# Mamba scan on one core: ScalarE's parts in another order in the first and last chunk, and other scan units whose product with B comes from GpSimd

## Chip, cores, metric

One core of a Trainium2 chip runs the whole kernel. The metric is device time in microseconds, the median over runs of the same program; lower is better. Engines: PE is TensorE, DVE is VectorE, ACT is ScalarE, POOL is GpSimd, SP issues the DMAs.

## What is computed

A tensor of 4 sequences x 1024 tokens x 256 passes through four residual blocks: Mamba, feed-forward with experts, linear attention, the same feed-forward again. Only the Mamba block is touched by this case:

```python
rn = resid * rsqrt(mean(resid * resid, -1) + EPS) * norm_w      # resid: layernorm of x
skip, x_in = rn @ skip_w.T, rn @ in_w.T                          # E = 512 channels
conv = conv_b + sum(xp[:, k:k + L, :] * conv_w[:, k] for k in range(4))
x = silu(conv)
delta = softplus(x @ wd1.T @ wd2.T + wd2_b)
A, Bm, Cm = -exp(A_log), x @ wB.T, x @ wC.T                      # N = 16 states
def step(h, inp):                                                # over the tokens
    d_l, b_l, c_l, x_l = inp
    h = exp(d_l[:, :, None] * A) * h + (d_l * x_l)[:, :, None] * b_l[:, None, :]
    return h, einsum('ben,bn->be', h, c_l)
y = (ys + x * W_D) * silu(skip)
out = resid + y @ out_w.T
```

## The kernel before

The residual stream (4096 tokens) stays in SBUF. The function `mamba` works in 8 chunks of 512 tokens, two to a sequence: an even chunk starts from state 0, an odd one from the state that the chunk before left (`carry`). A chunk has two passes over 256 channels each (two partition blocks), and a pass has 16 units, one for each state n. So there are 32 units in a chunk and 256 in all, numbered M. "Unit 6" below is unit 6 of its chunk, and a pool unit is one whose product with B is made by GpSimd.

For a unit M the engines do this:

- ScalarE: `decay`, two activations dA = exp(delta * A) of 128x512 into a ring of `A_RING` = 3 PSUM banks (line 796). A dA can be written when the scan three places before it is done.
- The product of delta*x with the row of B (128x1024). VectorE makes it (`mult`, line 950) from a PSUM bank `psB` into which TensorE spreads the row (`spread_B`, line 524; one bank, so it waits for VectorE's product before). In pool units GpSimd makes it (line 363) from a row that SP brings by DMA into a ring of two; GpSimd does it three units ahead (`AHEAD`), right behind output M - 3.
- VectorE: two scans (line 967), one for each partition block, then on to the next unit. Its order is: product of M + 1 if that isn't a pool unit, scan (M, 0), the chunk's gate product if it has one in this slot, scan (M, 1).
- GpSimd: the product with C (128x1024, line 396), in odd units of even chunks a copy of the last column (line 400), and the delta*x products (line 352) of the next chunk.
- TensorE: `nsum`, 8 transposing matmuls that add the unit into y (line 543), two units behind. U, where products, states and outputs live, is a ring of 6 units.

Beside this, each slot of a chunk holds parts of the next chunk's head (normalising, turning, in-projection, convolution by matmuls with `taps`, Silu, low-rank delta, B and C rows) and of the last chunk's tail (gate, back, out). Which part stands in which slot is written out by hand in `PE_AT`, `ACT_AT`, `DVE_AT` and `POOL_AT`; the key "first" replaces slots in chunk 0 and "late" adds parts in the last chunk, where statistics of the first tokens that the next block asks for are made. `BEHIND` says for which chunk a part works. Every engine runs its list strictly in order: in slot M ScalarE makes dA of unit M + 1 and then its parts, so a part that waits for TensorE holds up all later dA. Silu lives in another table set than Exp and Ln, so ScalarE loads a table before and after it. In chunk 0 the Silu of the gate (`silu_g`) runs directly behind the Silu of chunk 1's convolution (`silu_x`, slot 13), between the same two loads; in every other chunk it has slot 2.

`ON_POOL` names the pool units per pass: (2, 4, 7, 9, 12, 14) and (3, 7, 11, 14) in even chunks, (2, 4, 6, 9, 11, 13, 15) and (2, 5, 8, 11, 14) in odd ones; the first pass of chunk 0 has its own five.

Of the kernel before, what the change touches and what calls it, by code (L numbers as in the profile page):

```python
# [18 lines left out]
CHUNKS = TOKENS // CHUNK  # L19
TILES = CHUNK // P  # L20
KD = D // P
E, N, R, TAPS = 512, 16, 128, 4
# [38 lines left out]
PASSES = 2  # L61
PE_E = KE // PASSES
UNITS = PASSES * N
ALL_UNITS = CHUNKS * UNITS


def mamba(nc, res, dram, shared, norms):
# [7 lines left out]

    WARM = 4
    U_RING, C_RING, A_RING, B_RING = 6, 8, 3, 2
    FIRST_POOL, AHEAD = (3, 7, 10, 12, 15), 3
    ON_POOL = ((2, 4, 7, 9, 12, 14), (3, 7, 11, 14), (2, 4, 6, 9, 11, 13, 15), (2, 5, 8, 11, 14))
    ctx = ExitStack()  # L80
    with ctx:
        def sb(name, shape, dt=FP32):
# [40 lines left out]
        def blocks(quarter):  # L123
# [57 lines left out]
                          for d, name in ((0, "turn0"), (0, "turn1"), (2, "query"))] + [(29, "back1", CHUNKS - 1)]}  # L181
# [6 lines left out]
                  "late": [(0, "sum", 8), (1, "square", 8), (2, "sum", 9), (3, "square", 9), (7, "norm", 8),  # L188
                           (8, "sum", 10), (9, "turn0", 8), (9, "turn1", 8), (10, "norm", 9), (11, "query", 8),
                           (12, "turn0", 9), (12, "turn1", 9), (14, "query", 9), (16, "square", 10), (18, "sum", 11),  # L190
                           (19, "square", 11), (20, "norm", 10), (21, "high0", 0), (22, "turn0", 10),
# [10 lines left out]
        def parts_of(at, M):  # L202

            c, i = divmod(M, UNITS)
            slots = at["first"] if c == 0 and i in at["first"] else at
            chunks = [(name, c + BEHIND.get(name, 1)) for name in slots.get(i, ())]
            late = [(name, k) for slot, name, k in at["late"] if c == CHUNKS - 1 and slot == i]
            chunks = [(name, k) for name, k in chunks if 0 <= k < CHUNKS and (name, k) != ("back1", CHUNKS - 1)]
            return chunks + late
# [24 lines left out]
        def wait_freed(eng, name, k):  # L234
            b, i = PLACE[name, k]
            eng.wait_ge(free[b], i + 1)
# [16 lines left out]
            c, q, p, n = place(M)  # L253
            return UNITS // 2 * (c // 2) + (N * p + n) // 2 + 1

        pool_units = [M for M in range(ALL_UNITS) if M % N in (ON_POOL[M // N % (2 * PASSES)] if M >= N else FIRST_POOL)]
        BEFORE = [len([m for m in pool_units if m < M]) for M in range(ALL_UNITS)]

        def pair(p):
# [368 lines left out]
        def _(act):  # L628
# [153 lines left out]
            def silu_gate(k):  # L782

                for t in range(TILES):
                    wait_freed(act, f"sk{t}", k)
                g = gate[k % 2][:, :, :]
                nc.scalar.activation(g, g, ACT.Silu).then_inc(gate_ready, 1)

            def decay(s):

                c, q, p, n = place(s // PE_E)
                e = PE_E * p + s % PE_E
                if n == 0:
                    wait_freed(act, f"dt{e}", c)
                need(act, scan_done, s - A_RING + 1)
                nc.scalar.activation(dA[:, s % A_RING, :], delta[q][:, e, :], ACT.Exp,  # L796
                                     scale=negA[:, e, n:n + 1]).then_inc(dA_ready, 1)
# [37 lines left out]
            for M in range(ALL_UNITS):  # L835
                if M == 0:
                    part("dl2", 0)
                ahead = M + 2 if M < 2 else M + 1
                if M != 2 and ahead < ALL_UNITS:
                    decay(PE_E * ahead)  # L840
                    decay(PE_E * ahead + 1)
                if M == 0:
                    part("sk3", 0)
                elif M == 1:
                    part("dt3", 0)
                elif M == 3:
                    part("dl3", 0)
                elif M in (5, 8):
                    part("double", M // 8)
                for name, k in parts_of(ACT_AT, M):  # L850
                    if name[:4] == "silu" and (name, k) != ("silu_g", 0):
                        (silu_x if name == "silu_x" else silu_gate)(k)
                        if (name, k) == ("silu_x", 1):
                            silu_gate(0)
                        nc.scalar.preload_act_table_set(EXP_LN_SET)
                    elif name[:4] == "silu":
                        continue
                    else:
                        part(name, k)
            for name in ("high2", "high3"):  # L860
# [1391 lines left out]
def program(nc, dram, out):  # L2252


    with ExitStack() as ctx:
        def sb(name, shape, dt=FP32):
            return ctx.enter_context(nc.sbuf_tensor(name, shape, dt))

        res = sb("res", [P, TOKENS // P, D])
        shared, norms = Shared(nc, sb), Norms(sb)  # L2260
        mamba(nc, res, dram, shared, norms)
        between = Between(nc, sb)
        ffn(nc, res, dram, "f", shared, between, norms, True)
        attention(nc, res, dram, norms, shared, between)
        ffn(nc, res, dram, "g", shared, between, norms, False, out)
# [49 lines left out]
```

## Time and profile before

| | us |
|---|---|
| median of three runs | 1789.19 (1787.57 to 1790.89) |
| profiled execution, its own time | 1791.06 |
| its span, first to last instruction | 1789.3 |
| Mamba stage, up to VectorE's last scan | about 852 |

The profile is of one execution. Busy time of an engine is the sum of its instructions; where an instruction was held up, the row names the idle time before it and the engine that ended it, in brackets. A row with x2 or x4 merges instructions that follow each other, and its time runs from the first start to the last end. Ends overlap the next start by about 0.1 us on VectorE.

### The profile page before, as it was taken

The page shows a single profiled execution, that of the slowest core. Times are in us where ns is not written, and L with a number is a line of the kernel's source. Part 1 is how long each engine was busy: PE and PEld are TensorE (multiplying, and loading weights), DVE is VectorE, ACT ScalarE, POOL GpSimd, SP SyncE. Part 2 cuts the span into 40 slices and gives each one's busy share as a digit, 9 for nine tenths or more (in the row PEclk, how much of TensorE's full clock was granted, in tenths as well). Part 3 has the DMA queues.
Part 4 walks back from the last instruction along what each step waited for, and adds up shares of the span by engine and source line. Part 5 has one row for each costly group of instructions (what it writes and reads, how often), then busy time and mean ns, then how long its engine had stood idle before and what let it go on. Part 6 is the DMA issues. An engine that isn't in the chain of part 4 may idle for free. (4 is left out here: it accounts for less than half of the span.)

```text
span 1789.3 us, 26479 instructions
## 1 busy us (share of the span) xinstructions
PE 1686.4 (94%) x9294; PEld 1330.9 (74%) x9294; DVE 1453.3 (81%) x2301; ACT 1068.6 (60%) x1872; POOL 1063.4 (59%) x668
## 2 busy tenths in 40 slices
PE   8989999899999999877999999999999999999999
PEld 3556666666766666566888888888899788888888
DVE  6899999999999999999877777775366876666665
ACT  7887887878887886878443444433444444344442
POOL 3899999999999998999722222221445322222220
PEclk9999999999999999989999999999999999999999
DMA  6323433343433334362011111121000021111111
GB/s 214 107 94 111 120 112 114 105 127 107 115 106 111 122 109 119 97 214 80 17 38 26 29 33 36 34 54 30 1 0 1 1 60 44 45 43 48 48 47 38
DMA packets 116542, 132.18 MB, mean 74 GB/s; under 512 B 19008, under 2 KB 65216, under 8 KB 116288
## 3 DMA queue, kind: packets, MB, share of 16 engines
q1 hardware_dynamic: 116416, 130.59, 25.4%
q8 instruction: 69, 1.13, 0.2%
q14 instruction: 57, 0.47, 0.1%
HBM read 102.22 MB, written 4.72 MB: 60 GB/s over the span
## 5 line engine op out<-in xcount | busy, mean ns | idle before, releaser
L396 POOL TENSOR_TENSOR m_U<-m_U,m_C 128x1024 f32<-128x1024 f32 x255 | 554.3, 2193 | 43.0 <-DVE m_U L967 43.0
L543 PEld LDWEIGHTS m_y<-ident,m_U 128*128 128x128 f32 x2048 | 248.5, 146 | 106.7 <-issue 72.6
L967 DVE TENSOR_TENSOR_SCAN m_U<-m_dA,m_carry,m_U 128x512 f32<-128x512 f32 x256 | 309.8, 1264 | 9.3 <-ACT m_dA L796 8.5
L967 DVE TENSOR_TENSOR_SCAN m_U<-m_dA,m_U 128x512 f32<-128x512 f32 x256 | 295.2, 1204 | 11.3 <-ACT m_dA L796 11.3
L543 PE MATMUL m_y<-ident,m_U 128*128 128x128 f32 x2048 | 280.0, 282 | 20.0 <-POOL m_U L396 19.5
L796 ACT ACTIVATE m_dA<-high,m_negA 128x512 f32<-128x512 f32 x256 | 170.9, 684 | 57.1 <-DVE m_U L967 56.6
L796 ACT ACTIVATE m_dA<-even,m_negA 128x512 f32<-128x512 f32 x256 | 169.5, 683 | 42.0 <-DVE m_U L967 40.2
L1266 POOL TENSOR_TENSOR SW<-g_Rt 128x512 f32<-128x512 f32 x32 | 39.7, 1271 | 256.8 <-DMA g_CT<-SW 237.1
L1266 POOL TENSOR_TENSOR SW<-f_Rt 128x512 f32<-128x512 f32 x32 | 41.0, 1309 | 213.4 <-DMA f_CT<-SW 213.4
L524 PE MATMUL m_psB<-m_stack,m_pick 128*128 128x512 f32 x169 | 86.1, 509 | 40.0 <-DVE m_U L950 38.1
L1455 ACT ACTIVATE g_sil<-g_psG 128x512 f32<-128x512 f32 x64 | 38.3, 599 | 126.9 <-PE g_psG L1325 126.9
L1455 ACT ACTIVATE f_sil<-f_psG 128x512 f32<-128x512 f32 x64 | 38.3, 598 | 126.3 <-PE f_psG L1325 126.2
L1368 PE MATMUL f_psO<-weights_hi,f_H_hi 128*128 128x256 f32 x384 | 108.9, 284 | 4.8 <-DVE f_H_lo L1622 4.7
L1368 PE MATMUL g_psO<-weights_hi,g_H_hi 128*128 128x256 f32 x384 | 108.4, 282 | 0.7 <-DVE g_H_lo L1622 0.6
L1368 PE MATMUL f_psO<-weights_hi,f_H_lo 128*128 128x256 f32 x384 | 107.5, 280 | 0.0
L1368 PE MATMUL f_psO<-weights_lo,f_H_hi 128*128 128x256 f32 x384 | 107.5, 280 | 0.0
L1368 PE MATMUL g_psO<-weights_hi,g_H_lo 128*128 128x256 f32 x384 | 107.2, 279 | 0.0
L1368 PE MATMUL g_psO<-weights_lo,g_H_hi 128*128 128x256 f32 x384 | 107.2, 279 | 0.0
L433 PE MATMUL m_job<-turned 128*128 128x512 f32 x224 | 106.1, 596 | 0.7 <-ACT even L713 0.5
L950 DVE TENSOR_TENSOR m_U<-even,m_psB 128x1024 f32<-128x1024 f32 x88 | 105.1, 1195 | 0.6 <-PE m_psB L524 0.6
L1618 DVE TENSOR_TENSOR zns<-g_psU,g_sil 128x512 f32<-128x512 f32 x64 | 44.0, 688 | 73.9 <-PE g_psU L1325 72.5
L1842 POOL TENSOR_TENSOR a_rinv<-a_ssq,a_mhalf 128x64 f32<-128x64 f32 x6 | 63.2, 10549 | 59.0 <-DVE a_ssq L2117 59.0
(412 smaller groups left out, 4459.3 us busy)
## 6 DMA issues: line engine op xcount, KB each, us to landing
m_C<-bc_rows SPq DMA_DIRECT2D x256, 256.0 KB, 3.2
m_B<-bc_rows SPq DMA_DIRECT2D x87, 256.0 KB, 3.5
f_CT<-SW SPq DMA_DIRECT2D x128, 64.0 KB, 2.1
g_CT<-SW SPq DMA_DIRECT2D x128, 64.0 KB, 2.1
even<-in_ffn_w SPq DMA_DIRECT2D x16, 256.0 KB, 5.4
g_z_raw<-g_turned_z SPq DMA_DIRECT2D x112, 32.0 KB, 1.9
out<-res SPq DMA_DIRECT2D x7, 512.0 KB, 2.8
res<-in_x SPq DMA_DIRECT2D x1, 3072.0 KB, 12.6
```

The lines of the kernel that those rows point to most:

```text
L396: pool.tensor_tensor(weighted[:, at, :, :], state[:, at, :, :], C[:, M % C_RING, :].unsqueeze(1).to_broadcast([P, PE_E, CHUNK]), ALU.mult) ...
L433: ins = nc.tensor.matmul(out, w, x, start=first and k == 0, stop=last and k == len(pairs) - 1)
L524: nc.tensor.matmul(psB[:, :], pick[:, n:n + 1].to_broadcast([P, P]), stack[:, q, :], start=True, stop=True).then_inc(B_full, 1)
L543: last = nc.tensor.matmul(y[:, t, j * P:(j + 1) * P], weighted[:, M % U_RING, j, t * P:(t + 1) * P], ident[:, :], start=False, stop=n == N ...
L796: nc.scalar.activation(dA[:, s % A_RING, :], delta[q][:, e, :], ACT.Exp, scale=negA[:, e, n:n + 1]).then_inc(dA_ready, 1)
L950: nc.vector.tensor_tensor(state[:, M % U_RING, :, :], dx[q][:, pair(p), :], psB[:, :].unsqueeze(1).to_broadcast([P, PE_E, CHUNK]), ALU.mul ...
L967: nc.vector.tensor_tensor_scan(u, dA[:, s % A_RING, :], u, carry[:, e, n:n + 1] if q else 0.0, ALU.mult, ALU.add).then_inc(scan_done, 1)
L1266: pool.tensor_tensor(S[:, j, :, :], Rt[:, j // 2, 0, j % 2, 0:TOP].unsqueeze(2).to_broadcast(SPREAD), Rt[:, j // 2, 1, j % 2, :].unsqueeze ...
L1368: last = nc.tensor.matmul(psO[:, j // 2, (j % 2) * D:(j % 2 + 1) * D], H[a][:, i % RING, j * P:(j + 1) * P], lower[b][:, i, :], start=i == ...
L1455: nc.scalar.activation(to[:, i % 2, :], psG[:, i % 2, :], ACT.Silu).then_inc(g_free, 1)
L1618: nc.vector.tensor_tensor(to, u, s, ALU.mult).then_inc(u_free, 1)
L1842: pool.tensor_tensor(rinv[:, at, :], ssq[:, at, :], mhalf[:, :, :], ALU.pow).then_inc(rinv_ready, 1)
```

## The change

Three things move; no arithmetic is added or taken away.

1. Pool units are named pass by pass for the whole stage. Chunk 0 gets (3, 7, 9, 11, 13) and (3, 7, 11, 14), odd chunks 1, 3, 5 (1, 3, 5, 7, 9, 11, 13) and (2, 5, 8, 11, 14), even chunks 2, 4, 6 (2, 4, 7, 9, 11, 13) and (3, 7, 11, 14), chunk 7 (1, 4, 7, 9, 12, 14) and (2, 4, 7, 9, 12, 14). Each chunk has as many as before; in chunk 7 one goes from the first pass to the second.
2. Chunk 0 on ScalarE: the first convolution bank and in1 are taken in slot 5, behind dA of unit 6, instead of slot 4; the Silu of the gate moves from slot 13 to slot 15 and gets its own pair of table loads; the doubling of the residual in place moves from slots 5 and 8 to 6 and 17 (chunks 0 and 1).
3. Chunk 7 on ScalarE: the sums of block 9 move from slot 2 to 3, its squares from 3 to 6.

```diff
@@ -75,8 +75,8 @@
 
     WARM = 4
     U_RING, C_RING, A_RING, B_RING = 6, 8, 3, 2
-    FIRST_POOL, AHEAD = (3, 7, 10, 12, 15), 3
-    ON_POOL = ((2, 4, 7, 9, 12, 14), (3, 7, 11, 14), (2, 4, 6, 9, 11, 13, 15), (2, 5, 8, 11, 14))
+    EVEN, ODD, AHEAD = ((2, 4, 7, 9, 11, 13), (3, 7, 11, 14)), ((1, 3, 5, 7, 9, 11, 13), (2, 5, 8, 11, 14)), 3
+    ON_POOL = ((3, 7, 9, 11, 13), (3, 7, 11, 14)) + (ODD + EVEN) * (CHUNKS // 2 - 1) + ((1, 4, 7, 9, 12, 14), (2, 4, 7, 9, 12, 14))
     ctx = ExitStack()
     with ctx:
         def sb(name, shape, dt=FP32):
@@ -184,8 +184,8 @@
                   15: ("out0",), 16: ("low",), 18: ("bc",), 19: ("bl", "dt0"), 20: ("sk0", "dl0"), 21: ("dt1",),
                   22: ("sk1", "dl1"), 23: ("dt2",), 24: ("sk2", "dl2"), 25: ("dt3",), 26: ("sk3", "dl3"),
                   27: ("norm",), 28: ("double", "out1"), 29: ("back0",), 30: ("back1",),
-                  "first": {3: (), 4: ("cv0", "in1")},
-                  "late": [(0, "sum", 8), (1, "square", 8), (2, "sum", 9), (3, "square", 9), (7, "norm", 8),
+                  "first": {2: (), 3: (), 4: (), 5: ("cv0", "in1"), 15: ("silu_g",)},
+                  "late": [(0, "sum", 8), (1, "square", 8), (3, "sum", 9), (6, "square", 9), (7, "norm", 8),
                            (8, "sum", 10), (9, "turn0", 8), (9, "turn1", 8), (10, "norm", 9), (11, "query", 8),
                            (12, "turn0", 9), (12, "turn1", 9), (14, "query", 9), (16, "square", 10), (18, "sum", 11),
                            (19, "square", 11), (20, "norm", 10), (21, "high0", 0), (22, "turn0", 10),
@@ -253,7 +253,7 @@
             c, q, p, n = place(M)
             return UNITS // 2 * (c // 2) + (N * p + n) // 2 + 1
 
-        pool_units = [M for M in range(ALL_UNITS) if M % N in (ON_POOL[M // N % (2 * PASSES)] if M >= N else FIRST_POOL)]
+        pool_units = [M for M in range(ALL_UNITS) if M % N in ON_POOL[M // N]]
         BEFORE = [len([m for m in pool_units if m < M]) for M in range(ALL_UNITS)]
 
         def pair(p):
@@ -845,16 +845,12 @@
                     part("dt3", 0)
                 elif M == 3:
                     part("dl3", 0)
-                elif M in (5, 8):
-                    part("double", M // 8)
+                elif M in (6, 17):
+                    part("double", M // 17)
                 for name, k in parts_of(ACT_AT, M):
-                    if name[:4] == "silu" and (name, k) != ("silu_g", 0):
+                    if name[:4] == "silu":
                         (silu_x if name == "silu_x" else silu_gate)(k)
-                        if (name, k) == ("silu_x", 1):
-                            silu_gate(0)
                         nc.scalar.preload_act_table_set(EXP_LN_SET)
-                    elif name[:4] == "silu":
-                        continue
                     else:
                         part(name, k)
             for name in ("high2", "high3"):
```

## Rows read from the trace of the kernel before

**Rows 1.** The page: busy time per engine; the DMAs of B's rows, us to landing.
```profile
PE 1686.4 (94%) x9294; PEld 1330.9 (74%) x9294; DVE 1453.3 (81%) x2301; ACT 1068.6 (60%) x1872; POOL 1063.4 (59%) x668
...
m_B<-bc_rows SPq DMA_DIRECT2D x87, 256.0 KB, 3.5
```

**Rows 2.** Stretches in chunks 0, 3, 7: length, busy PE, PEld, DVE, ACT, POOL; clock.
```profile
31.65:134.55 102.90, 90.89 (x401) 54.91 (x400) 93.46 (x85) 84.67 (x150) 86.97 (x61) 0.97 0.34 112
...
358.38:460.54 102.16, 95.99 (x469) 65.30 (x468) 99.95 (x87) 82.38 (x141) 100.47 (x56) 0.97 0.37 116
...
764.00:853.00 89.00, 65.50 (x374) 52.77 (x372) 86.74 (x74) 71.11 (x140) 84.68 (x54) 0.88 0.46 147
```

**Rows 3.** Waits of VectorE in the Mamba stage: total, times, longest, in us.
```profile
DVE m_U L967 <- ACT m_dA L796: 19.8, 18, 3.5
...
DVE m_U L967 <- POOL m_U L363: 0.6, 2, 0.3
```

**Rows 4.** VectorE in order of time, chunk 0: start, us, instruction, idle before it.
```profile
51.31 2.33 DVE L967 TENSOR_TENSOR_SCAN m_U<-m_dA,m_U 128x512 f32<-128x512 f32 x2
57.16 2.34 DVE L967 TENSOR_TENSOR_SCAN m_U<-m_dA,m_U 128x512 f32<-128x512 f32 x2 [3.52 <-ACT m_dA L796]
59.41 1.20 DVE L950 TENSOR_TENSOR m_U<-even,m_psB 128x1024 f32<-128x1024 f32 x1
60.52 2.33 DVE L967 TENSOR_TENSOR_SCAN m_U<-m_dA,m_U 128x512 f32<-128x512 f32 x2
...
83.85 1.20 DVE L950 TENSOR_TENSOR m_U<-even,m_psB 128x1024 f32<-128x1024 f32 x1
88.44 2.34 DVE L967 TENSOR_TENSOR_SCAN m_U<-m_dA,m_U 128x512 f32<-128x512 f32 x2 [3.40 <-ACT m_dA L796]
...
99.58 1.22 DVE L935 TENSOR_TENSOR even<-even,m_y 128x1024 f32<-128x1024 f32 x1 [0.97 <-PE m_y L543]
```

**Rows 5.** ScalarE in order of time, chunk 0.
```profile
54.16 0.69 ACT L704 ACTIVATE high<-m_job,m_convb 128x512 f32<-128x512 f32 x1 [3.54 <-PE m_job L433]
...
61.29 0.69 ACT L704 ACTIVATE high<-m_job,m_convb 128x512 f32<-128x512 f32 x1 [0.44 <-PE m_job L433]
...
81.33 1.28 ACT L775 ACT_TABLE_LOAD   x1
82.62 1.91 ACT L775 ACTIVATE high<-high 128x2048 f32<-128x2048 f32 x1
...
87.65 1.91 ACT L796 ACTIVATE m_dA<-even,m_negA 128x512 f32<-128x512 f32 x3
```

**Rows 6.** TensorE in order of time, chunk 0.
```profile
56.47 0.48 PE L524 MATMUL m_psB<-m_stack,m_pick 128*128 128x512 f32 x1
...
59.37 1.88 PE L433 MATMUL m_job<-turned 128*128 128x512 f32 x4
```

**Rows 7.** GpSimd in order of time, from chunk 2 to chunk 3.
```profile
343.55 4.38 POOL L396 TENSOR_TENSOR m_U<-m_U,m_C 128x1024 f32<-128x1024 f32 x2
...
347.95 2.06 POOL L363 TENSOR_TENSOR m_U<-high,m_B 128x1024 f32<-128x1024 f32 x1
349.91 4.39 POOL L396 TENSOR_TENSOR m_U<-m_U,m_C 128x1024 f32<-128x1024 f32 x2
```

**Rows 8.** VectorE in order of time, chunk 1.
```profile
183.47 4.79 DVE L967 TENSOR_TENSOR_SCAN m_U<-m_dA,m_carry,m_U 128x512 f32<-128x512 f32 x4
...
190.80 2.46 DVE L967 TENSOR_TENSOR_SCAN m_U<-m_dA,m_carry,m_U 128x512 f32<-128x512 f32 x2 [1.42 <-ACT m_dA L796]
```

**Rows 9.** Chunk 7, ScalarE in order of time.
```profile
763.81 1.28 ACT L796 ACTIVATE m_dA<-high,m_negA 128x512 f32<-128x512 f32 x2
```

**Rows 10.** Chunk 7, VectorE in order of time.
```profile
764.59 2.46 DVE L967 TENSOR_TENSOR_SCAN m_U<-m_dA,m_carry,m_U 128x512 f32<-128x512 f32 x2 [2.54 <-ACT m_dA L796]
```

**Rows 11.** End of chunk 7, GpSimd in order of time.
```profile
845.08 6.49 POOL L396 TENSOR_TENSOR m_U<-m_U,m_C 128x1024 f32<-128x1024 f32 x3
```

**Rows 12.** End of chunk 7, TensorE in order of time.
```profile
852.97 1.09 PE L543 MATMUL m_y<-ident,m_U 128*128 128x128 f32 x8 [0.26 <-DVE m_U L1010]
```

## Prediction

> **What bounds the kernel now.** I read the page first. TensorE is the busiest engine over the whole span [rows 1], but that is an average over a scan stage and the feed-forward and attention stages behind it. The change touches only the scan stage, so I cut this stage into stretches [rows 2]. In chunk 3 VectorE works 99.95 of 102.16 us, GpSimd 100.47, ScalarE 82.38 and TensorE 95.99. VectorE and GpSimd are both full there, and neither can hide much of the other's delay. In chunk 0 VectorE works only 93.46 of 102.90 us.
>
> Then I asked what VectorE waits for: 18 waits for dA from ScalarE make up 19.8 us, and two for a GpSimd product 0.6 us [rows 3]. The change gives VectorE the same number of instructions in every chunk, so about 20 us is all that it can win. The rest was read in order of time. Chunk 0 has its two long waits at unit 6 (3.52 us) and unit 15 (3.40), and one of 0.97 in front of the gate's product [rows 4]. Odd chunks wait 1.42 us at unit 15 [rows 8]; chunk 7 waits 2.54 at unit 4 [rows 10].
>
> **Prices.** Two scans take 2.25 us (57.16 to 59.41) and a product of VectorE 1.11 (59.41 to 60.52) [rows 4]; with a carried state two scans take 2.36 (4.72 for four, from 4.79 less the overlap) [rows 8]. Two outputs' products with C on GpSimd take 4.28 and one product with B 1.96, 6.24 together (343.55 to 347.95, a copy of 0.14 among it; 347.95 to 349.91) [rows 7].
>
> **Chunk 0, the convolution.** Before, ScalarE waits until 54.16 for the first convolution bank, then for in1, and only then makes dA of unit 6 [rows 5]. After, dA of unit 6 comes first: VectorE goes on at 51.31 + 2.25 = 53.56 instead of 57.16 and is free at 55.81. But its next product needs B spread by TensorE, which ends at 56.47 + 0.48 = 56.95 [rows 6]. I take it that TensorE's order gives it no earlier, since TensorE works without a gap there. So product 8 ends at 58.1 and scans 7 at 60.35. Unit 8 needs a dA that stands behind the second convolution bank, which TensorE delivers at 59.37 + 1.88 = 61.25 [rows 6] and ScalarE copies from 61.29 [rows 5]. With 0.6 for the copy and 0.65 for the dA, unit 8 starts at 62.6: a new wait of 2.25 us. So the 3.52 us only move: 1.15 on the product and 2.25 on unit 8 take their place.
>
> From there the doubling of chunk 1 (four instructions, 2 us) is gone from slot 8. VectorE's units 8 to 14 have products 10, 12, 14 and 15, so: scans 8 to 64.85, product and scans 9 to 68.2, a wait of 0.15 behind the sums, scans 10 to 70.6, product and scans 11 to 73.95, scans 12 to 76.2, product 14 to 77.3. The first scan of unit 13 ends at 78.45.
>
> **Chunk 0, the Silu.** Before, ScalarE's load, two Silus and load run from 81.33 to 87.65 [rows 5], 6.3 us with a ring of three dA. After, one Silu stands there. A chunk that already does it so needs 6.15 us from the end of the first scan of unit 13 (183.47 + 1.18 = 184.65) to the start of unit 15 (190.80) [rows 8]. That gives 84.6 for unit 15 instead of 88.44, with equally many products behind it. VectorE's own work in between is 1.12 + 1.11 + 2.25 + 1.11 = 5.59, so 0.6 stays as a wait. The second Silu (two loads of 1.28, one activation of 1.9 [rows 5]) now follows unit 16's dA: the last dA ahead of it ends at about 86.5, the block at 91.0, and unit 17's dA at 91.7, where VectorE arrives at 91.3. A wait of 0.4 stays. The gate's product waited 0.97 us for TensorE [rows 4], which had itself idled on VectorE's stall; I take this wait as gone. Doubling chunk 1 at slot 17 costs 2 us of a ScalarE that was waiting for TensorE's bank there, hence nothing; without that cover it would be up to 2 us. Gain: 88.44 - 84.6 = 3.84 up to unit 15, less 0.4, plus 0.97, so 4.4 us. The bounds are 0 (every wait moves, as the first does) and the 102.90 - 93.46 = 9.4 us that VectorE idles in this stretch [rows 2].
>
> The row shows a Silu starting at 82.62, 1.29 us after its load began at 81.33 [rows 5], so a switch costs what the load costs. The Trainium skill (ScalarE: Activation LUTs, What ACT_TABLE_LOAD costs) puts a drain of about 1.38 us on top and advises to batch calls by table set, which speaks against splitting two Silus; by its figure the added pair would cost 5.3 instead of 2.6 us of ScalarE, and the gain in chunk 0 would be some 2.8 us smaller.
>
> **Chunks 1, 3 and 5, first pass.** GpSimd's products move from units 2, 4, 6, 9, 11, 13, 15 to 1, 3, 5, 7, 9, 11, 13. What it does for ScalarE: VectorE has one more product (15) between unit 13 and unit 15, so the wait of 1.42 at unit 15 falls to about 0.3. What it does for GpSimd: seven products stand at every second unit, and a pair of units costs it 6.24 us where VectorE needs 2 x 2.36 + 1.11 = 5.83. I follow GpSimd from 343.55 [rows 7], where it is already late: output 30 ends at 345.7, product 1 at 347.66, output 31 and the copy at 349.94, output 0 at 352.08, product 3 at 354.04, then every 6.24 us: product 5 at 360.28, 7 at 366.52, 9 at 372.76, 11 at 379.0, 13 at 385.24. VectorE without such a wait would reach unit 13 at about 384.1. So it waits for products 9, 11 and 13 (0.3 to 0.4 us each) and starts unit 13 at 385.25. Before, unit 13 started at 183.47 in chunk 1 [rows 8], and chunk 3 lies 201.9 us behind chunk 1, so at 385.4. From there 1.18 + 6.15 lead to unit 15 at 392.6, and before it was 190.80 + 201.9 = 392.7. The wait for ScalarE is turned into waits for GpSimd: gain 0 per odd chunk. The bounds are the loss of 1.5 us (GpSimd's waits on top of ScalarE's) and a gain of 1.4. I take 0, as both engines are counted from rows. B's rows come by SP's queue, two buffers deep; a landing takes 3.5 us [rows 1] and a product comes every 6.24, so they stay hidden.
>
> **Chunks 2, 4 and 6** get 11 and 13 instead of 12 and 14. VectorE's products around Silu are the same (15 and 16), so their waits of about half a microsecond at units 4 and 15 stay. Product 13 is ready when VectorE comes, by the same kind of count with nothing to spare. Gain 0, bounds 0.5 either way each.
>
> **Chunk 7.** Sums and squares of the second asked block stand right behind Silu's second load; dA of unit 4 comes at 763.81 and VectorE waits 2.54 us [rows 9, 10]. Moving the sums one slot on takes 1.87 us off this wait, and moving the squares takes the next one (under 1 us) away. Before, VectorE waits 2.54 there and 89.00 - 86.74 - 0.59 = 1.67 behind it [rows 2, 10], together 4.2; after, by the count, 0.2 at unit 4 and about 0.5 each at units 12 and 14 for GpSimd: 3 us to win. But GpSimd works 84.68 of 89.00 us there [rows 2] and has six instead of five products in the second pass. Its last output ends at 845.08 + 6.45 = 851.53 [rows 11]; of its 4.3 us without work 1.5 lie behind that, so it can come at most 2.8 earlier, and counted instruction by instruction it comes 2.0 earlier. TensorE's last transposes, at 852.97 [rows 12], stand one group (0.95) behind it and come at 850.5: gain 2.4 us, bounds 0 and 3.2. Everything behind hangs on this end and moves with it.
>
> **Sum.** 4.4 + 0 + 0 + 2.4 = 6.8 us. The profiled execution took 1791.06 (span 1789.3 and 1.8 around it) and becomes 1784.3. It lies 1.9 above the median of the runs, 1789.19, so the forecast is 1782.4 us. A measurement can tell about 0.2% (3.6 us) from no change.
>
> **Rivals.**
> - *The odd chunks gain as well.* If GpSimd enters the pass with less delay than the rows show, the 1.1 us at unit 15 are won in three chunks, and 1 us more in chunk 0: 6.8 + 3.3 + 1 = 11.1, 1778.1 us. Against it: it enters 2.8 us late in chunk 3 [rows 7]. Chance 0.17.
> - *The waits only move.* In chunk 0 the second move, of Silu, ends like the first; GpSimd's second pass keeps chunk 7's end. Half of each gain is left, or GpSimd takes 1 us more per odd chunk: about 3 us gained, 1786.2 us. For it: GpSimd is as full as VectorE [rows 2]. The batching rule of that page of the Trainium skill would put the result here too. Chance 0.22.
> - *Slower: TensorE falls behind in chunk 0.* Its clock is granted at 0.97 of full in chunk 0 and at 0.88 in chunk 7 [rows 2]. VectorE's product 8 and unit 8 now wait on TensorE. If it runs at the lower level (1.2 GHz) in units 6 to 14, four convolution matmuls take 3.8 instead of 1.88 [rows 6], and a unit 5.3 instead of 2.7: about 2 us over VectorE's 3.36, in nine units up to 17 us, so 1800 us. From six such units on it eats the gain and shows as slower. Against it: it has no pause there, and the change makes none. Chance 0.10.
> - *The forecast, 3.6 to 9 us gained:* 0.51. Its own range is 1780 to 1785.6.
>
> The faster rival and the forecast give 0.68 faster, the second 0.22 the same, the third 0.10 slower. The range from 1776 to 1788 leaves out the slower rival and the far ends.
>
> **What would show it.** In chunk 0: unit 6 without a wait, a wait of 2 us at unit 8 for dA and of 1 us at product 8 for TensorE, two pairs of table loads, and under 1 us at unit 15. In odd chunks: three to five waits of 0.3 to 0.4 us for a GpSimd product where there were none, and unit 15 at the same distance from the chunk's start. In chunk 7: unit 4 waiting 0.2 to 0.7 us. The period of two chunks stays at 201.9 us; if it falls, the first rival holds. GpSimd entering the odd chunks earlier, or TensorE spreading B earlier in chunk 0, would make me wrong.

## The result, and the profile after

| | before | after |
|---|---|---|
| median in us, seven runs each | 1790.89 (1787.57 to 1792.31) | 1785.43 (1783.87 to 1787.0) |
| profiled execution | 1791.06 | 1785.69 |
| its span | 1789.3 | 1784.0 |

The ratio of the times is 0.9973, with a 95% interval of 0.9963 to 0.9983. The kernel is faster by 0.27%, which is 4.8 us, with 3.0 and 6.6 as its bounds (the means lie 4.7 us apart, the medians 5.5). Forecast were 6.8 us and 1782.4. The sign and the range hold; the gain was put 2 us too large, and most of that lies in one term, chunk 7. The forecast time is 3.0 us too low, because the kernel before has its median at 1790.89 over seven runs and not at the 1789.19 of three that the forecast started from: 1.7 us are that, 1.3 us the smaller gain in the medians.

Busy times hardly change beside [rows 1]. ScalarE has two instructions more, the second pair of table loads.

```profile
PE 1684.4 (94%) x9294; PEld 1328.2 (74%) x9294; DVE 1453.8 (81%) x2301; ACT 1071.9 (60%) x1874; POOL 1063.0 (60%) x668
```

The waits of VectorE in the Mamba stage, against [rows 3] (columns: total, times, longest):

```profile
DVE m_U L963 <- ACT m_dA L796: 8.5, 17, 2.2
DVE m_U L963 <- POOL m_U L363: 3.9, 10, 0.8
DVE m_U L946 <- PE m_psB L524: 2.1, 3, 1.1
```

Waits for ScalarE fall from 19.8 to 8.5 us. Of these 11.3 us, 3.3 come back as waits for GpSimd (0.6 to 3.9) and 1.5 as waits of products for B spread by TensorE (0.6 to 2.1). Only about half of what vanished is gain in time. The list of waits alone doesn't say where, so the stage is read in order of time.

In the stretch that answers to the first of [rows 2], VectorE now works 97.62 us instead of 93.46:

```profile
31.36:134.26 102.90, 91.03 (x409) 54.96 (x407) 97.62 (x88) 90.36 (x158) 91.07 (x63) 0.97 0.37 115
```

**Chunk 0, VectorE**, against [rows 4]:

```profile
56.70 1.22 DVE L946 TENSOR_TENSOR m_U<-even,m_psB 128x1024 f32<-128x1024 f32 x1 [1.12 <-PE m_psB L524]
...
62.38 2.34 DVE L963 TENSOR_TENSOR_SCAN m_U<-m_dA,m_U 128x512 f32<-128x512 f32 x2 [2.21 <-ACT m_dA L796]
...
84.58 2.34 DVE L963 TENSOR_TENSOR_SCAN m_U<-m_dA,m_U 128x512 f32<-128x512 f32 x2 [0.65 <-ACT m_dA L796]
...
91.92 3.45 DVE L963 TENSOR_TENSOR_SCAN m_U<-m_dA,m_U 128x512 f32<-128x512 f32 x3 [0.53 <-ACT m_dA L796]
95.29 1.19 DVE L931 TENSOR_TENSOR even<-even,m_y 128x1024 f32<-128x1024 f32 x1
```

The wait of 3.52 at unit 6 is gone. In its place stand 1.12 on product 8, for TensorE, and 2.21 at unit 8, for dA. Unit 15 waits 0.65 where it waited 3.40. The gate's product (95.29) no longer waits.

**Chunk 0, ScalarE**, against [rows 5]:

```profile
53.88 0.69 ACT L704 ACTIVATE high<-m_job,m_convb 128x512 f32<-128x512 f32 x1 [0.91 <-PE m_job L433]
...
61.01 0.69 ACT L704 ACTIVATE high<-m_job,m_convb 128x512 f32<-128x512 f32 x1 [1.63 <-PE m_job L433]
...
77.37 0.69 ACT L704 ACTIVATE high<-m_job,m_convb 128x512 f32<-128x512 f32 x1 [0.44 <-PE m_job L433]
...
79.27 1.28 ACT L775 ACT_TABLE_LOAD   x1
80.56 1.91 ACT L775 ACTIVATE high<-high 128x2048 f32<-128x2048 f32 x1
...
86.61 1.28 ACT L787 ACT_TABLE_LOAD   x1
```

Each of the first three is ScalarE taking a convolution bank from TensorE as soon as it is there (the first, second and fourth of four). One Silu stands in front of unit 15's dA, and the other follows at 86.61 with a load of its own. The load that opens this block starts 47.91 us behind the first scan (79.27 - 31.36); before it was 49.68 (81.33 - 31.65).

**Chunk 1, VectorE**, against [rows 8]:

```profile
172.75 4.81 DVE L963 TENSOR_TENSOR_SCAN m_U<-m_dA,m_carry,m_U 128x512 f32<-128x512 f32 x4 [0.31 <-POOL m_U L363]
...
179.01 2.46 DVE L963 TENSOR_TENSOR_SCAN m_U<-m_dA,m_carry,m_U 128x512 f32<-128x512 f32 x2 [0.33 <-POOL m_U L363]
...
186.35 2.46 DVE L963 TENSOR_TENSOR_SCAN m_U<-m_dA,m_carry,m_U 128x512 f32<-128x512 f32 x2 [0.29 <-ACT m_dA L796]
```

Unit 15 waits 0.29 instead of 1.42, but two units ahead of it wait 0.31 and 0.33 for a GpSimd product. From the gate's product in chunk 0 to this unit pass 91.06 us (95.29 to 186.35); before it was 91.22 (99.58 to 190.80).

**Chunk 7, VectorE**, against [rows 10]:

```profile
757.63 2.46 DVE L963 TENSOR_TENSOR_SCAN m_U<-m_dA,m_carry,m_U 128x512 f32<-128x512 f32 x2 [0.29 <-ACT m_dA L796]
...
773.52 2.46 DVE L963 TENSOR_TENSOR_SCAN m_U<-m_dA,m_carry,m_U 128x512 f32<-128x512 f32 x2 [0.65 <-POOL m_U L363]
...
783.75 4.81 DVE L963 TENSOR_TENSOR_SCAN m_U<-m_dA,m_carry,m_U 128x512 f32<-128x512 f32 x4 [0.84 <-POOL m_U L363]
...
790.01 2.46 DVE L963 TENSOR_TENSOR_SCAN m_U<-m_dA,m_carry,m_U 128x512 f32<-128x512 f32 x2 [0.33 <-POOL m_U L363]
```

Unit 4 waits 0.29 instead of 2.54. Units 9, 12 and 14 wait 0.65, 0.84 and 0.33 for GpSimd.

**Chunk 7, GpSimd and SP's queue.** Two fences, each in order of time; an SP row is a DMA being issued.

```profile
753.23 2.04 POOL L363 TENSOR_TENSOR m_U<-high,m_B 128x1024 f32<-128x1024 f32 x1
...
760.17 2.18 POOL L396 TENSOR_TENSOR m_U<-m_U,m_C 128x1024 f32<-128x1024 f32 x1 [0.35 <-PE m_y L543]
...
771.49 2.00 POOL L363 TENSOR_TENSOR m_U<-high,m_B 128x1024 f32<-128x1024 f32 x1 [1.02 <-issue]
```

```profile
746.80 0.32 SPq L298 DMA_DIRECT2D m_B<-bc_rows  x1
...
762.26 0.34 SPq L308 DMA_DIRECT2D late<-in_W_q  x1
...
765.03 0.43 SPq L298 DMA_DIRECT2D m_B<-bc_rows  x1
```

GpSimd's product 9 starts at 771.49 after 1.02 us without work. It needs a row of B. The row's buffer is free once product 4 is done, at 753.23 + 1.96 = 755.19. But the row is issued at 765.03: SP stands for 11.2 us in front of the DMAs of the next block's weights (762.26 is the first), which wait for TensorE to turn the last two banks of the gated output (`back2`, `back3`, line 500), and the row is queued behind them. The view of m_B, cut to this one issue, gives the time from issue to landing (shortest, median, longest, here of one):

```profile
DMA to landing us min/median/max: 6.3/6.3/6.3
```

It lands at 765.03 + 6.3 = 771.3. The next two rows are 13 us after and 13 us before, each from 0.26 us ahead of the first issue of weights (762.26 and 765.56). The DMA engines are busy for 0.80 and 0.75 of them, so the fetch loads them about as much in both kernels (last three columns: granted clock, DMA share, GB/s):

```profile
762.00:775.00 13.00, 8.01 (x44) 6.88 (x42) 12.35 (x12) 11.89 (x32) 11.72 (x10) 0.74 0.80 230
```

```profile
765.30:778.30 13.00, 6.07 (x28) 4.66 (x26) 12.27 (x12) 9.41 (x22) 11.26 (x9) 0.64 0.75 229
```

The weights wait for `back3`, and the change itself puts this later. TensorE after, then before:

```profile
761.26 0.50 PE L524 MATMUL m_psB<-m_stack,m_pick 128*128 128x512 f32 x1 [1.17 <-DVE m_U L946]
761.60 0.60 PE L500 MATMUL m_job<-ident,even 128*128 128x128 f32 x4
```

```profile
764.90 0.60 PE L500 MATMUL m_job<-ident,even 128*128 128x128 f32 x4
```

The row at 761.26 spreads B for unit 8. It is new in this slot, since units 4 and 7 are pool units now where it was 4 and 6, and it waits 1.17 us for VectorE's product 6; `back3` stands behind it. Counted from the gate's product in unit 2 of the chunk (751.49, before 756.20), the fetch starts after 10.77 us instead of 9.36, so 1.4 us later.

The end of chunk 7, against [rows 11] and [rows 12]:

```profile
839.61 6.49 POOL L396 TENSOR_TENSOR m_U<-m_U,m_C 128x1024 f32<-128x1024 f32 x3
```

```profile
846.15 2.17 PE L543 MATMUL m_y<-ident,m_U 128*128 128x128 f32 x16 [0.57 <-POOL m_U L396]
```

From the first scan of the stage (31.36, before 31.65) to the end of GpSimd's last output it takes 814.7 us instead of 819.9. The last transposes end 5.7 us earlier on the clock of the trace, 5.45 without the start-up.

### The profile page after: what moved, and what is told of

Same layout as the page of the kernel before. It is cut to its first block and busy times, and to the rows that moved or that the text cites. A ratio compares the mean times of both kernels' runs of the same rounds, so it can differ in the third digit from the quotient of the medians.

```text
span 1784.0 us, 26484 instructions
## 1 busy us (share of the span) xinstructions
PE 1684.4 (94%) x9294; PEld 1328.2 (74%) x9294; DVE 1453.8 (81%) x2301; ACT 1071.9 (60%) x1874; POOL 1063.0 (60%) x668
```

## The measure used below

One profile of each kernel is cut at two gate products of VectorE that all of them have: the one in unit 18 of chunk 0 and the one in unit 2 of chunk 7. Column one runs from the first scan to the former (after: 95.29 - 31.36 = 63.93), column two from there to the latter, column three to the first part of the last gate product.

```
                          chunk 0    chunks 1-6   chunk 7    sum
before                     67.93       656.62      97.90    822.45
after                      63.93       656.20      96.88    817.01
chunk 0 alone              63.94       656.02      98.01    817.97
chunk 7 alone              67.98       656.85      97.29    822.12
steady chunks alone        67.95       657.06      98.02    823.03
convolution back in 4      63.93       656.77      97.29    817.99
one pair of loads          65.11       656.90      97.45    819.46
chunk 7, one product less  63.92       656.37      96.94    817.23
fewer taps in chunk 1      60.41       656.30      97.18    813.89
odd chunks 2 to 14         64.01       652.47      96.74    813.22
fetch later                63.91       656.58      95.85    816.34
both                       63.92       652.65      95.94    812.51
both, convolution later    63.92       652.95      95.91    812.78
```

Chunk 0 repeats within 0.1 us. The other two columns scatter more: chunks 1 to 6 from 656.02 to 657.06 with either set of pool units, chunk 7 from 97.90 to 98.02 with the old one and from 96.74 to 97.45 with the new. A single profile can't tell less than that there, so I compare groups of them.

## Which part carries the gain

**Chunk 0 alone.** Pool units and late parts are those of before, except in chunk 0.

```diff
-    EVEN, ODD, AHEAD = ((2, 4, 7, 9, 11, 13), (3, 7, 11, 14)), ((1, 3, 5, 7, 9, 11, 13), (2, 5, 8, 11, 14)), 3
-    ON_POOL = (...) + (ODD + EVEN) * (CHUNKS // 2 - 1) + ((1, 4, 7, 9, 12, 14), (2, 4, 7, 9, 12, 14))
+    EVEN, ODD, AHEAD = ((2, 4, 7, 9, 12, 14), (3, 7, 11, 14)), ((2, 4, 6, 9, 11, 13, 15), (2, 5, 8, 11, 14)), 3
+    ON_POOL = (...) + (ODD + EVEN) * (CHUNKS // 2 - 1) + ((2, 4, 6, 9, 11, 13, 15), (2, 5, 8, 11, 14))
-    (3, "sum", 9), (6, "square", 9)
+    (2, "sum", 9), (3, "square", 9)
```

> The kernel before with only chunk 0 changed (ScalarE's order there and chunk 0's list of pool units); chunks 1 to 7 as before. My theory: most of the gain stands here, and what chunk 0 wins is carried to the end: 4.0 us faster than before (the position of the gate's product in chunk 0 went from 99.58 to 95.29 us, of which 0.3 were there at the stage's start), ratio about 0.9978. Rival: what chunk 0 wins is given back later unless the later lists change too: under 2 us. Odd chunks keep their wait of 1.42 us at unit 15, chunk 7 its 2.5 at unit 4.

Measured: 1787.31, ratio 0.9978 (0.9968 to 0.9988). Chunk 0 gains 3.99 us, and the other columns stay within their scatter. Chunk 0 carries most of the gain.

**Chunk 7 alone.** Chunk 0's order and pool units and all the middle are those of before; chunk 7 has the new pool units and the sums and squares in slots 3 and 6.

> The kernel before with only chunk 7 changed (its two lists of pool units, the sums and squares of block 9 one and three slots later). My theory after the trace: VectorE's wait at unit 4 falls from 2.5 to 0.3 us, but GpSimd's chain through the chunk sets the end, and the stage's end comes only 0.6 to 1.1 us earlier: ratio 0.9994 to 0.9997. Rival, as I had predicted: 2.4 us, ratio 0.9987.

Measured: 1791.01, ratio 0.9997 (0.9988 to 1.0006). Chunk 7 takes 97.29 instead of 97.90. The same waits for GpSimd stand there as in the whole change (0.92, 0.85, 0.32), and GpSimd has 1.25 us without work ahead of product 9. The fetch of weights starts 10.78 us behind the gate's product in unit 2, as in the whole change. So what chunk 7 lacks is its own doing and doesn't come from chunk 0.

**Steady chunks alone.** Only chunks 1 to 6 have the new pool units.

> The kernel before with only the lists of pool units of chunks 1 to 6 changed. My theory: waits for ScalarE at unit 15 of the odd chunks are turned into waits for GpSimd's products, no gain and no loss: 0 to 0.6 us faster, ratio 0.9997 to 1.0. Rival: the lists are worth 1.1 us in each of three odd chunks once they stand alone, 3.3 us, ratio 0.998.

Measured: 1791.19, ratio 0.9998 (0.9989 to 1.0007). VectorE in chunk 1:

```profile
177.10 4.81 DVE L967 TENSOR_TENSOR_SCAN m_U<-m_dA,m_carry,m_U 128x512 f32<-128x512 f32 x4 [0.32 <-POOL m_U L363]
...
183.33 2.46 DVE L967 TENSOR_TENSOR_SCAN m_U<-m_dA,m_carry,m_U 128x512 f32<-128x512 f32 x2 [0.31 <-POOL m_U L363]
...
190.68 2.46 DVE L967 TENSOR_TENSOR_SCAN m_U<-m_dA,m_carry,m_U 128x512 f32<-128x512 f32 x2 [0.29 <-ACT m_dA L796]
```

Unit 15 starts at 190.68, before at 190.80 [rows 8]. The wait of 1.42 has become three, of 0.32, 0.31 and 0.29, beside a fourth of 0.16 earlier. Over all profiles, chunks 1 to 6 take 656.50 with the old units (mean of three) and 656.60 with the new (mean of seven). This part is worth nothing, as forecast.

## Chunk 0: what sets unit 15

**Convolution back in slot 4.** The whole change, but the first bank is taken ahead of unit 6's dA again.

```diff
-    "first": {2: (), 3: (), 4: (), 5: ("cv0", "in1"), 15: ("silu_g",)},
+    "first": {2: (), 3: (), 4: ("cv0", "in1"), 15: ("silu_g",)},
```

> The changed kernel, but chunk 0's first convolution bank and in1 are taken in slot 4 again, ahead of dA of unit 6. My theory: TensorE's deliveries in units 4 to 8 set VectorE's pace there, so the two waits of the changed kernel (1.12 before product 8, 2.21 at unit 8) become one of about 3.5 at unit 6 and nothing is lost: within 0.4 us of the changed kernel, ratio to before about 0.997. Rival: the move is what wins the 3.5 us, and without it the kernel is 2 to 3.5 us slower than the changed one.

Measured: 1786.47, ratio 0.9975 (0.9965 to 0.9984). Units 6 and 15 of VectorE:

```profile
56.76 2.34 DVE L963 TENSOR_TENSOR_SCAN m_U<-m_dA,m_U 128x512 f32<-128x512 f32 x2 [3.52 <-ACT m_dA L796]
...
84.46 2.34 DVE L963 TENSOR_TENSOR_SCAN m_U<-m_dA,m_U 128x512 f32<-128x512 f32 x2 [0.65 <-ACT m_dA L796]
```

The old wait of 3.52 is back at unit 6, and those on product 8 and unit 8 are gone. Unit 15 starts 84.46 - 31.24 = 53.22 us behind the first scan; in the changed kernel it is 84.58 - 31.36 = 53.22. Moving the first bank is worth 0.0 us in chunk 0: it trades one wait for two.

**One pair of loads.** The whole change, but the gate's Silu follows the convolution's at slot 13, between the same loads.

```diff
-    15: ("silu_g",)},
+    },
...
                         (silu_x if name == "silu_x" else silu_gate)(k)
+                        if (name, k) == ("silu_x", 1):
+                            silu_gate(0)
```

> The changed kernel, but in chunk 0 the gate's Silu stands again directly behind the Silu of slot 13, between the same two table loads. My theory: ScalarE saves two loads of 1.28 us, but its block is one Silu (1.9 us) longer; VectorE's wait at unit 15 grows from 0.65 to about 2.5 us and the wait of 0.5 at unit 17 goes: 1.4 us slower than the changed kernel, so 3.5 to 4 us faster than before, ratio about 0.998. Rival, batching by table set: the saved loads win, and it is 1 to 2.6 us faster than the changed kernel.

Measured: 1788.72, ratio 0.9985 (0.9976 to 0.9994). ScalarE, then VectorE's unit 15:

```profile
79.57 1.28 ACT L775 ACT_TABLE_LOAD   x1
80.87 1.92 ACT L775 ACTIVATE high<-high 128x2048 f32<-128x2048 f32 x1
82.69 1.89 ACT L787 ACTIVATE even<-even 128x2048 f32<-128x2048 f32 x1
84.60 1.28 ACT L855 ACT_TABLE_LOAD   x1
```

```profile
86.69 2.34 DVE L965 TENSOR_TENSOR_SCAN m_U<-m_dA,m_U 128x512 f32<-128x512 f32 x2 [2.44 <-ACT m_dA L796]
```

Unit 15 waits 2.44 and starts 55.03 us behind the first scan, 1.81 later than in the changed kernel; the second Silu takes 1.9. At the gate's product 1.18 of it are left, since unit 17 no longer waits. So the split gains 1.2 us in chunk 0 although ScalarE executes two more loads of 1.28; the two ratios differ by 2.1 us, with intervals that overlap. The other 2.8 us of chunk 0's gain come from what stays different here: the pool units and the doubling moved out of slots 5 and 8. Of these, 1.8 stand ahead of the Silus (the load at 79.57 starts 47.91 behind the first scan, before 49.68), and 1.0 behind them, where the gate's product no longer waits for TensorE (0.97 before, [rows 4]). I didn't part the pool units from the doubling. The Trainium skill (ScalarE: Activation LUTs, Table sets: the hidden batching unit) advises to do all activations of one table set before switching. This pair of kernels goes the other way: VectorE has three dA of lead at most, and what it paid for was not the number of loads but the length of the block in which ScalarE makes no dA.

**Fewer taps.** The changed kernel with two of the four taps in chunk 1's convolution: half of its matmuls are left out, on TensorE alone.

```diff
-    for t in ((2, 3) if more else (0, 1))],
+    for t in (((2, 3) if more else (0, 1)) if k != 1 else ((3,) if more else (0,)))],
```

> The changed kernel, but the convolution of chunk 1 (which TensorE makes in chunk 0) takes two of its four taps: eight matmuls of 512 columns less, 3.4 us of TensorE, part of the computation left out. If TensorE's convolution banks pace chunk 0, the second bank comes about 1.7 us earlier, VectorE's wait at unit 8 falls from 2.2 to about 0.5 us, and unit 15 starts 1.5 to 2.5 us earlier than 53.2 us after the first scan; 1.5 to 2.5 us faster than the changed kernel. Rival: the ring of dA and ScalarE's own parts pace it (6.15 us from unit 13 on), and unit 15 stays within 0.3 us of 53.2.

Measured: 1780.09, ratio 0.9943 (0.9926 to 0.996). Chunk 0 takes 60.41 instead of 63.93. VectorE:

```profile
56.83 4.67 DVE L963 TENSOR_TENSOR_SCAN m_U<-m_dA,m_U 128x512 f32<-128x512 f32 x4
...
81.27 2.34 DVE L963 TENSOR_TENSOR_SCAN m_U<-m_dA,m_U 128x512 f32<-128x512 f32 x2 [0.47 <-ACT m_dA L796]
```

The row at 56.83 holds four scans, units 7 and 8, where the changed kernel waits 1.12 and 2.21. Unit 15 comes at 81.27 - 31.57 = 49.70 instead of 53.22. These 3.5 us are the sum of the two waits (3.3) and a little at unit 15. That is more than the 1.5 to 2.5 us expected: only the wait at unit 8 had been counted, and the one on product 8 went as well.

The four convolution banks say the same. ScalarE starts to take them 22.5, 29.65, 38.0 and 46.0 us behind the first scan in the changed kernel and in every other order of ScalarE tried on it (first bank in slot 4, one pair of loads, second bank later), each time after a wait for TensorE; with fewer taps it is 21.5, 26.2, 33.8 and 41.8, with no wait. So in the first half of chunk 0 the pace is set by TensorE's work, the convolution among it, and none of these orders of ScalarE changes it.

## Odd chunks and chunk 7

**Odd chunks 2 to 14.** The changed kernel with seven evenly spaced pool units in odd chunks, each one unit later than in the change.

```diff
-    ((1, 3, 5, 7, 9, 11, 13), (2, 5, 8, 11, 14))
+    ((2, 4, 6, 8, 10, 12, 14), (2, 5, 8, 11, 14))
```

> The changed kernel with the first pass of the odd chunks 1, 3, 5 on pool units 2, 4, 6, 8, 10, 12, 14 (as many). GpSimd is then never late by my count (product 2 has 1.1 us to spare as before the change, product 12 about 0.6), and product 15 still stands between unit 13 and unit 15 to cover Silu. My theory: no waits for GpSimd's products in these passes, 0.3 to 0.5 us left at unit 15, 0.9 us won per odd chunk, 2.7 us in all: ratio to before about 0.9957. Rival: GpSimd's throughput over the pass is the bound whatever the order, and nothing is won (ratio as the changed kernel's, 0.997).

Measured: 1781.61, ratio 0.9954 (0.994 to 0.9967). VectorE in chunk 1 has no wait for GpSimd, and unit 15 comes here:

```profile
185.05 2.46 DVE L963 TENSOR_TENSOR_SCAN m_U<-m_dA,m_carry,m_U 128x512 f32<-128x512 f32 x2 [0.29 <-ACT m_dA L796]
```

That is 153.86 behind the first scan instead of 154.99. Chunks 1 to 6 take 652.47 instead of 656.20, 1.2 us less per odd chunk where 0.9 were expected. The change had the gain in its hand and lost it by one unit: GpSimd comes into an odd chunk late [rows 7], and seven products at every second unit need one unit more to be made in time, while product 15 is still VectorE's.

**Chunk 7, one product less.** GpSimd makes eleven products in chunk 7 instead of twelve.

```diff
-    ((1, 4, 7, 9, 12, 14), (2, 4, 7, 9, 12, 14))
+    ((1, 4, 7, 9, 12, 14), (2, 5, 8, 11, 14))
```

> The changed kernel with chunk 7's second pass on pool units 2, 5, 8, 11, 14: one product fewer for GpSimd (1.96 us), one more for VectorE (1.11 us). If GpSimd's chain sets chunk 7's end, its last output comes up to 1.96 us earlier and VectorE's last scan 1.1 us later than now (it has 0.4 to spare): 0.5 us slower to 0.5 us faster, as VectorE becomes the bound at once. If VectorE's waits are the bound alone, it is 1.1 us slower.

Measured: 1785.48, ratio 0.9976 (0.9966 to 0.9986); chunk 7 takes 96.94 against 96.88. GpSimd has 1.71 us without work in the second pass now, waiting for VectorE:

```profile
807.00 2.19 POOL L396 TENSOR_TENSOR m_U<-m_U,m_C 128x1024 f32<-128x1024 f32 x1 [1.71 <-DVE m_U L963]
```

So the twelfth product isn't what chunk 7 lacks: moving one product from GpSimd to VectorE in the second pass gives nothing.

**Fetch later.** The DMAs of the next block's weights are issued from two units later on, so the row of B for product 9 stands ahead of them in SP's queue.

```diff
-    FETCH, PARTS = SECOND_LAST + C_RING, PIECES * KE
+    FETCH, PARTS = SECOND_LAST + C_RING + 2, PIECES * KE
```

> The changed kernel with the fetch of the feed-forward weights begun two units later in chunk 7. In the changed kernel SP's queue waits about 12 us for the banks that free the weights' place, and B's row for unit 9 is behind that wait and then shares the DMA engines with the weights: it lands 6.3 us after its issue and GpSimd stands 1.0 us. My theory: with the fetch behind this row, the row is there in time, GpSimd's 1.0 us goes, and with it most of it from the end: 0.6 to 1.0 us faster than the changed kernel. Rival: the row is late because its buffer is free late, and nothing changes; or the weights land too late for ScalarE's copy in slot 21 and it is 1 to 2 us slower.

Measured: 1783.72, ratio 0.9963 (0.995 to 0.9977). SP, then GpSimd's product 9:

```profile
756.01 0.32 SPq L298 DMA_DIRECT2D m_B<-bc_rows  x1
...
762.99 0.34 SPq L308 DMA_DIRECT2D late<-in_W_q  x1
```

```profile
771.14 1.99 POOL L363 TENSOR_TENSOR m_U<-high,m_B 128x1024 f32<-128x1024 f32 x1
```

The row is issued at 756.01, as soon as product 4 has freed its buffer, and product 9 (771.14) follows without a pause. VectorE's wait at unit 9 is gone, and units 12 and 14 wait 0.53 and 0.33. Counted from the gate's product in unit 2, GpSimd's last output ends 1.8 us earlier than before the change, and in the changed kernel 0.8. Chunk 7 takes 95.85 us. The three kernels with this edit take 95.90 in the mean, the seven that have the new chunk 7 without it (one of them with eleven products) 97.11, the three old ones 97.98. So the late row costs 1.2 of the 2.1 us that chunk 7's change can gain, and 0.9 are left.

**Both.** Odd chunks 2 to 14 and the later fetch together.

> The changed kernel with both mends: odd chunks 1, 3, 5 on pool units 2, 4, 6, 8, 10, 12, 14 in the first pass, and the fetch of the weights two units later. By my theory they act at different places and add up: about 3.5 and 1.5 us less than the changed kernel, so 1780.5 us, ratio to before 0.994. Rival: chunk 7's end is GpSimd's and takes back what comes earlier; then no more than the better of the two alone (0.9954).

Measured: 1781.8, ratio 0.9949 (0.9936 to 0.9963), 9.1 us faster than before. In the table the two edits add up: alone they save 3.8 and 0.7 us of 817.01, together 4.5 (812.51, the least of all). Expected were 3.5 and 1.5, so 1780.5, and the second is smaller. By the time alone this kernel can't be told from the odd chunks' edit without the other.

**Both, with the second bank later.** In chunk 0 the second convolution bank is taken later too, behind the next dA.

```diff
-    5: ("cv0", "in1"), 15: ("silu_g",)},
+    5: ("cv0", "in1"), 6: (), 7: ("cv1",), 8: ("in2", "sum"), 15: ("silu_g",)},
```

> The kernel with both mends, and in chunk 0 the second convolution bank taken in slot 7 and in2 in slot 8, each behind the next dA. If TensorE's deliveries pace VectorE in units 6 to 10 of chunk 0, the wait of 2.2 us at unit 8 goes but shorter ones come behind it (about 1.1 at unit 10, 0.4 at unit 11), and 0.7 us are won by unit 15. Rival: the waits are ScalarE's own order alone, and 2 us are won.

Measured: 1782.08, ratio 0.9949 (0.9936 to 0.9963). VectorE:

```profile
67.26 2.34 DVE L964 TENSOR_TENSOR_SCAN m_U<-m_dA,m_U 128x512 f32<-128x512 f32 x2 [1.18 <-ACT m_dA L797]
...
71.04 2.34 DVE L964 TENSOR_TENSOR_SCAN m_U<-m_dA,m_U 128x512 f32<-128x512 f32 x2 [0.33 <-ACT m_dA L797]
...
84.89 2.34 DVE L964 TENSOR_TENSOR_SCAN m_U<-m_dA,m_U 128x512 f32<-128x512 f32 x2 [1.18 <-ACT m_dA L797]
```

The waits behind unit 8 come as expected (1.18 and 0.33 at units 10 and 11, and 0.17 at unit 12), but the 0.7 us by unit 15 don't: it waits 1.18 instead of 0.65 and starts 53.21 behind the first scan, as ever, and the gate's product stands at 63.92, unchanged. It is the third order of the first banks that ends at the same place, and the kernel with fewer taps shows why.

## Why the prediction was right, and where it was not

**Chunk 0: the steps held, the term was 0.4 too large.** Forecast and measured: 1.15 and 1.12 on product 8, 2.25 and 2.21 at unit 8, 0.6 and 0.65 at unit 15, 0.4 and 0.53 at unit 17, and the gate's wait gone. ScalarE's block was put at 86.5 to 91.0 and stands at 86.61 to 91.11. Of the 0.4 us, 0.27 stand at unit 15: it was forecast 84.6 - 31.65 = 52.95 behind the first scan and comes 53.22 behind it. That 84.6 and 84.58 agree as they stand is luck, as the profile after starts its first scan 0.29 earlier. The forecast let the block of Silu start when the ring of dA allowed it, as in chunk 1; here ScalarE's last wait ahead of it is for TensorE's fourth convolution bank (0.44 at 77.37). The other 0.13 are unit 17's wait. The sum also took 0.97 for the gate's wait, which is gone. The dearer switch that the prediction set against all this, 2.8 us less in chunk 0, isn't seen: the load at 86.61 is followed 1.29 later by its activation. The prediction had the end of the convolution as a wait that moves, and that was right. It did not say that this makes the first edit worthless by itself.

**Odd chunks: 0 forecast, 0 measured.** Three waits of 0.3 to 0.4 at products 9, 11 and 13 were forecast; chunk 1 shows 0.15, 0.31 and 0.33, the kernel with the steady chunks alone 0.16, 0.32 and 0.31. The count of GpSimd from its delay at the chunk's start [rows 7] gave this. The period of two chunks was to stay at 201.9; from unit 15 of chunk 1 to unit 15 of chunk 3 it is 201.8 after, and 201.7 before. The rival in which the odd chunks gain fell, and the kernel with units 2 to 14, where the period is 200.5, shows that the gain was one unit away.

**Even chunks: 0 forecast.** They are part of the same column and show nothing above its scatter.

**Chunk 7: 2.4 forecast, 1.0 in the profile and 0.9 in the mean.** The failed step is "they stay hidden", said of B's rows from a landing of 3.5 us and a product every 6.24 [rows 1]. It was worked out for odd chunks, and chunk 7 got no sentence on SP at all. There the row for product 9 can be issued only behind the fetch of weights. This was so before as well (SP, then GpSimd):

```profile
765.56 0.34 SPq L308 DMA_DIRECT2D late<-in_W_q  x1
...
768.33 0.43 SPq L298 DMA_DIRECT2D m_B<-bc_rows  x1
```

```profile
776.46 2.00 POOL L363 TENSOR_TENSOR m_U<-high,m_B 128x1024 f32<-128x1024 f32 x1
```

The row landed 6.0 us after its issue, at 774.3, with 2.1 us to spare. After, GpSimd is ready for product 9 at 770.47, 6.0 us earlier, but the fetch comes only 3.3 us earlier (762.26 instead of 765.56), and the landing takes 6.3 us. So 2.1 - 2.7 - 0.3 = -0.9, and 1.02 is the wait. Within the chunk, from the gate's product in unit 2, GpSimd is ready 1.3 us earlier and the fetch starts 1.4 us later, the latter behind the spread of B for unit 8. That this spread is the cause is read from the traces; no run changed it alone. GpSimd was forecast to end 2.0 us earlier within the chunk. It stood 1.02 for the row and 0.35 for TensorE, and came 0.8 earlier. With the row early it comes 1.8 earlier and the chunk gains 2.1, close to the 2.4. The waits show the same: 0.2 to 0.7 at unit 4 held (0.29), the 0.5 each at units 12 and 14 are 0.84 and 0.33 (0.53 and 0.33 with the row early), and the 0.65 at unit 9 was not foreseen.

**Sum.** 4.0 + 0.4 + 1.0 = 5.4 us in this pair of profiles, where 6.8 were forecast. The 0.4 of chunks 1 to 6 lies within their scatter; by the means of all profiles it is 4.0 - 0.1 + 0.9 = 4.8, which is also what the ratio gives. The result lies as near to the second rival's 3 us as to the 6.8. What lies behind the stage gave back 0.43 in this pair and the start-up gave 0.29; neither repeats in a way that I could tie to the change. For chunk 7 that rival is right that a wait moves, but it had GpSimd's second pass in mind, and the kernel with eleven products shows that this isn't the place. For chunk 0 it is wrong, as the Silu part held. The slower rival had nothing behind it: TensorE's granted clock is 0.97 in chunk 0 as before.

**Open.** How the 2.8 us of chunk 0 divide between pool units and the doubling wasn't tried, nor whether TensorE's order can give the convolution earlier. Single profiles show a slip of 0.3 to 0.7 us at places that differ from kernel to kernel; its cause stays open.

## What to carry to other kernels

Where an order of work makes one engine's operand needed earlier, look up where that operand's DMA is issued and what its queue waits for ahead of it; here a row with 2 us to spare became the bound when its user moved 6 us and the work ahead of it in the queue only 3. Look as well at what the new order puts ahead of that work on other engines. A wait that sits behind a producer moves when the consumer is reordered; cut the producer's work in one experiment before trying a second order. And cut all profiles at the same few instructions: the total couldn't separate 0.9 from 2.1 us in the last chunk, the three columns over several kernels could.

## What was not expected of the hardware

The DMA of a 256 KB row of B takes 3.5 us in the median [rows 1] and 6.0 and 6.3 us, before and after, when weights are fetched beside it. A table load and the activation behind it start 1.29 us apart (79.27 and 80.56, 86.61 and 87.90), in both places; no other cost of the switch is seen.
